# The order of softmax work within a pair of steps: both maxima first, and both exponentials one slot later

**Profile.** How to read it: one execution, slowest core, us unless ns; L and a number is a source line. 1 busy time by engine, 2 the same in 40 slices (tenths; PEclk the granted TensorE clock), 3 DMA queues, 4 the chain that set the end, 5 groups by cost and what they waited for, 6 DMA issues and landing times.

```text
span 1299.4 us, 36482 instructions
## 1 busy us (share of the span) xinstructions
PE 1196.6 (92%) x12288; PEld 975.5 (75%) x12288; DVE 1116.7 (86%) x1828; ACT 951.8 (73%) x1755; POOL 1068.3 (82%) x1429
## 2 busy tenths in 40 slices
PE   5899999999999999867799999999999999999985
PEld 3788788888888888765577777777777777777764
DVE  3899999999999999947888888888888888888873
ACT  3677677777777777645688878888887877787762
POOL 1688877777777777687999999999999999999962
PEclk8899999999999999989999999999999999999998
DMA  5100000000000000002111111212112121111110
GB/s 151 35 14 13 14 14 14 10 12 12 12 12 12 12 8 10 14 5 54 35 45 45 44 44 43 53 38 50 44 49 52 44 54 43 49 48 49 44 32 25
DMA packets 87051, 44.14 MB, mean 34 GB/s; under 512 B 43908, under 2 KB 80176, under 8 KB 86960
## 3 DMA queue, kind: packets, MB, share of 16 engines
q1 hardware_dynamic: 86960, 42.95, 12.9%
HBM read 19.86 MB, written 6.29 MB: 20 GB/s over the span
## 4 chain that ended last, share of the span: by engine, by line
POOL 39%; DVE 19%; PE 19%; issue 19%; ACT 1%; POOLq 1%; DVEq 1%; ACTq 0%
POOL probs L662 10%; POOL rnorm L725 7%; POOL kT L714 6%; POOL probs L775 3%; PE bank L1556 3%; DVE mx L1112 3%; POOL kT L728 3%; DVE sums L1101 2%; DVE fmx L1315 2%; PE bank L1591 2%; PE bank L1517 2%; PE bank L1535 2%; PE bank L1417 2%; DVE f_sum L1298 2%; DVE qT L1198 2%
## 5 line engine op out<-in xcount | busy, mean ns | idle before, releaser
L662 POOL TENSOR_TENSOR probs<-probs,coef 128x1024 f32<-128x1024 f32 x128 | 240.8, 1903 | 5.0
L725 POOL TENSOR_TENSOR rnorm<-norm,halves 128x8 f32<-128x8 f32 x128 | 214.1, 1672 | 10.7
L862 ACT ACTIVATE probs<-probs 128x1024 f32<-128x1024 f32 x128 | 135.3, 1057 | 58.8 <-DVE probs L1118 56.8
L1112 DVE TENSOR_REDUCE mx<-bank 128x16 f32<-128x1024 f32 x128 | 155.7, 1216 | 17.8 <-PE bank L1417 17.3
L714 POOL TENSOR_TENSOR kT<-qT 128x512 f32<-128x512 f32 x128 | 163.6, 1278 | 7.2 <-DVE qT L1198 7.2
L1118 DVE TENSOR_TENSOR probs<-bank,mx 128x1024 f32<-128x1024 f32 x128 | 156.5, 1222 | 6.4
L1101 DVE TENSOR_REDUCE sums<-probs 128x16 f32<-128x1024 f32 x128 | 154.1, 1213 | 2.1 <-ACT probs L862 2.0
L1401 PE MATMUL bank<-ident,probs 128*128 128x128 f32 x1024 | 140.1, 280 | 8.6 <-ACT wT L856 5.1
L728 POOL TENSOR_TENSOR kT<-kT,rnorm 128x512 f32<-128x512 f32 x128 | 133.4, 1042 | 10.0
L856 ACT ACTIVATE wT<-bank 128x512 f32<-128x512 f32 x256 | 136.9, 587 | 0.9 <-PE bank L1401 0.9
L1401 PEld LDWEIGHTS bank<-ident,probs 128*128 128x128 f32 x1024 | 113.3, 142 | 28.7 <-issue 15.1
(11 more groups left out here) (133 smaller groups left out, 3061.7 us busy)
## 6 DMA issues: line engine op xcount, KB each, us to landing
probs<-f_v SPq DMA_DIRECT2D x96, 128.0 KB, 2.3
res<-stage_x SPq DMA_DIRECT2D x48, 128.0 KB, 3.7
xn<-in_x SPq DMA_DIRECT2D x16, 128.0 KB, 2.2
xr<-in_x SPq DMA_DIRECT2D x16, 128.0 KB, 2.1
stage_x<-xo SPq DMA_DIRECT2D x32, 64.0 KB, 1.6
hn<-stage_x SPq DMA_DIRECT2D x32, 64.0 KB
mn<-mid SPq DMA_DIRECT2D x64, 32.0 KB
stage_x<-yo SPq DMA_DIRECT2D x16, 128.0 KB, 2.1
```

The source lines that it names most:

```text
L662: nc.gpsimd.tensor_tensor(out=e[:, :, :, :], in0=e[:, :, :, :], in1=coef[r % 2][:, 2, A_REP * at:A_REP * (at + 1), :].unsqueeze(3).broadca ...
L725: nc.gpsimd.tensor_tensor(out=rnorm[:, at], in0=norm2[:, 1, at], in1=halves[:, 0:F_HEADS], op=ALU.pow).then_inc(rnorm_set, 1)
L862: nc.scalar.activation(e[:, :, :, :], e[:, :, :, :], ACT.Exp).then_inc(exp_done, 1)
L1112: nc.vector.tensor_reduce(mx[s % 2][:, :, :], score_pair(s), AX.X, ALU.max).then_inc(max_set, 1)
```

**Starting point.**

- time, median of 3 runs: 1297.5 us (1297.39 to 1300.35)
- the profiled execution's own time: 1301.19 us
- its span: 1299.4 us
- granted TensorE clock, mean: 0.982
- busy, 30 to 560 us (first attention): PE 506.62, VectorE 501.09, ScalarE 387.43, GpSimd 393.34 of 530 us

**Task.**

```python
# x: (16, 256, 128); NH 16, NKV 4, HD 64, SPLIT 64
h = dynamic_conv(x, ...)                       # gate from the mean of x, 3 taps per channel
q, k, v = heads(h @ w_q.T), heads(h @ w_k.T), heads(h @ w_v.T)
scores = einsum('bhqd,bhckd->bhcqk', q, kc) * HD ** -0.5
w = softmax(scores, axis=-1)                   # over the 64 keys of a chunk
sum_w = w.sum(axis=-1, keepdims=True)
combined = (einsum('bhcqk,bhckd->bhcqd', w, vc) * sum_w).sum(axis=2)
out = combined / (sum_w.sum(axis=2) + 1e-09)
x = layernorm(x + out @ w_o.T)
x = layernorm(x + ffn(x, ...))                 # not touched
```

**Patch.** VectorE: the second maximum of a pair moves ahead of the first subtraction. The layer norm's two operations are parted: the statistics stand between the second maximum and the first subtraction, and the aggregation, a function of its own now, after the second subtraction. ScalarE: the exponential of a pair's first step moves from the end of its slot to the next slot, behind the first weight copies; the second step's stays where it was, behind the first fill of that slot.

```diff
@@ scalar, a_body
                     if exists(turn, s, PV_LAG):
                         weights_copied(n - PV_LAG, 0)
+                    if exists(turn, s, A_GROUP):
+                        exponentials(n - 2, s - 2)
                     filled(p, A_FILLS[quarter][0][:1])
-                    if exists(turn, s, 1):
+                    if exists(turn, s, A_GROUP):
                         exponentials(n - 1, s - 1)
                     filled(p, A_FILLS[quarter][0][1:])
...
                         values_weighted(i, late)
                         values_weighted(i, late + 1)
-                    if exists(turn, s):
-                        exponentials(n, s)
@@ vector
                 dve.wait_ge(read["out"], j + 1)
                 nc.vector.bn_stats(stat[r][:, :], y[r][:, :]).then_inc(y_step, 1)
+
+            def aggregated(i, at):
+
+                j, r = A_SLOTS * i + at, at % 2
                 dve.wait_ge(y_step, 2 * j + 1)
                 dve.sem_inc(stats_waited, 1)
                 nc.vector.bn_aggr(mv[r][:, :], stat[r][:, :]).then_inc(y_step, 1)
@@ vector, a_body
                         total_inverted(j - 1, 1 - r)
                     if exists(turn, s):
-                        subtracted(n, s)
+                        maximum(n + 1, s + 1)
                     if closes:
                         statistics(i, (s - OUT_LAG) // A_KV)
+                    if exists(turn, s):
+                        subtracted(n, s)
                     if starts:
                         gate_weights(1)
                     if exists(turn, s):
-                        maximum(n + 1, s + 1)
                         subtracted(n + 1, s + 1)
+                    if closes:
+                        aggregated(i, (s - OUT_LAG) // A_KV)
```

**Predicted.** TensorE and VectorE were taken to share the pace of the first attention. 0.72 - 0.25 - 0.25 = 0.22 us per batch, 3.5 us over 16 batches, gave 1294.0 us, 8 times in 10 between 1287.5 and 1300.5 us.

**Effect.** Faster: a run takes 0.53% less time than it did.

The changed kernel takes 1290.57 us (median of 5 runs, 1290.18 to 1294.51) against 1297.53 us; the ratio is 0.9947, 95% interval [0.9929, 0.9965]. That is 7.0 us less, where 3.5 us were forecast.

The account below looks back on a forecast made before the run.

Parts of the forecast that it names:

- What is removed: First attention, VectorE: short stops between an operation and its own reader, 0.72 us per batch, 11.5 us over 16 batches.
- two of 0.16 us: VectorE's aggregation waits about 0.16 us for the layer norm's statistics, two times per batch.
- four of 0.10 us: VectorE's second subtraction starts 0.10 us after its maximum ended, counted for each of a batch's four slots.
- What is given back: First attention: part of the saving is lost again to later waits, 0.25 + 0.25 us of 0.72 us per batch.
- the second exponential: On ScalarE after first exponential and copy; VectorE's second sum loses 0.15 us in one slot, 0.10 us in another.
- the wait for the scores: VectorE's first maximum waits in about one slot per batch; there another 0.2 us saved is worth nothing, summed as 0.25.
- a slot with other VectorE work: First attention: such a slot loses nothing to the second exponential, nor does one without a copy.
- The way to slower: ScalarE's first exponential, behind weight copies, late 0.3 us in 64 slots: 19 us against 11.5 saved, about 1305 us; slower 0.19.

**Why the prediction was right in direction, and its sum too small.**

- **Main cause.** The kernel gained 7.0 us because VectorE, which has hardly an idle moment in the first attention (busy 501 of 530 us before), no longer stops between a maximum and the subtraction that reads it, nor between the layer norm's statistics and their aggregation. From a pair's first maximum to what follows its subtractions it needs 0.60 and 0.57 us less in the two slots of a batch with a layer norm, 0.25 and 0.15 us in the other two. ScalarE's later exponentials are the condition, not the source: alone they gave 1297.74 us (ratio 0.9989), with a batch every 33.41 us against 33.42 before. VectorE's new order without them gave 1341.17 us (ratio 1.032), though VectorE's stretch with a layer norm shrank there too, from 5.48 to 4.89 us, as ScalarE then sits idle for the later subtraction, ahead of weight copies that TensorE needs.
- **What is removed: mis-sized.** The prediction added the idle gaps of the trace, two of 0.16 us and four of 0.10 us, to 0.72 us per batch. The starts of the instructions show 1.57 us. The gaps were only part: the records of two independent operations in a row overlap in this trace, and those of an operation and its reader did not. Two subtractions in a row, 1.21 us each in the mean, take 2.34 us after the change; before, a maximum and its subtraction, 1.23 us each, took 2.56 us (285.99 to 288.55). A sum made of start times would have found this.
- **What is given back: mis-sized, and in another place.** The prediction charged 0.25 us per batch to the second exponential and 0.25 us to the wait for the scores (its sentence on that wait says 0.2 us, with which its own sum would be 0.27 us per batch and 4.3 us), and said that a slot with other VectorE work loses nothing. The sums' waits for exponentials came to 0.13 us per batch and the growth of the wait for the scores to 0.41 us. The slot with other work lost most: the gate's weights, three elements wide, went from 340 to 949 ns, 0.61 us per batch, because they end only when GpSimd's multiplications end. In the form of the instruction that also sums, it took 0.18 + 0.08 us, and the kernel 1283.77 us, a ratio of 0.9884 to the kernel before against the change's own 0.9947, or some 8 us more gained; TensorE's product for the gate, which had waited 7.1 us in 400 us for these weights, then hardly waited for them, so whether the time had gone through VectorE or through TensorE stays open. The same edit on the kernel before brought 0.16% only. The Trainium skill, page "SBUF — State Buffer", section "Who interferes with whom", says that such a tensor-with-scalar instruction can take the port pair that VectorE shares with GpSimd, whoever comes first keeping it for the whole instruction, and that the form that also writes out its accumulator does not; by that rule the plain form, where it takes the pair, has to wait for GpSimd and the other not, and both traces agree, 0.94 against 0.18 us.
- **The net.** 1.57 us removed less 1.15 us found again in the waits leaves 0.42 us per batch; the distance of the gate's sums gives 0.39 us, 6.2 us over 16 batches. The prediction had 0.72 - 0.50 = 0.22 us, 3.5 us: two terms too small by about the same factor (2.2 and 2.3), and a difference too small with them. That the forecast still came within 3.5 us of the time was luck: the two errors have opposite signs.
- **The way to slower did not come.** The first exponential, behind weight copies that wait for TensorE, was feared to be late by 0.3 us in every slot. After the change VectorE's waits for exponentials were 1.5 us in 400 us, 0.2 us at most each.
- **The parted layer norm carries most of what arrived.** With the aggregation directly behind the statistics, all else as changed, the kernel took 1297.78 us (ratio 0.9984 [0.9972, 0.9996], against 0.9947 [0.9929, 0.9965] with the two parted). Of the batch's two slots with a layer norm only one seems to have counted, read from the trace and not parted by a run: there a later subtraction delays the exponential, the copy of the queries behind it, and TensorE's next projection, whose waits for that copy came to 2.4 us in 400 us (0.3 us in the whole change). In the other the wait for GpSimd swallowed the difference: the gate's weights took 541 ns in place of 949.

**What to carry to other kernels.**

Between an operation and its reader on the same engine, put work that is independent of both, and size the gain by the start times, not by the idle gaps of the profile. When a producer moves later, move the consumers on an in-order engine behind work that is ready, or the change can lose more than it saves (here the kernel took 3.2% longer than before). When an engine gets faster, look at which of its small instructions now fall under another engine's long one: an instruction whose duration grows without more data can be a wait in disguise.

**What the runs showed of the hardware that was not expected.**

A VectorE instruction on three elements per partition lasted 0.94 us while GpSimd's multiplication ran, and it ended within 0.03 us of its end; so did all 14 of these instructions between 40 and 540 us. VectorE's subtractions, each of 1024 elements per partition, took 1.21 us in the mean of all 128, beside the same multiplications, no longer than before (1.22 us); the form that also sums took 0.18 us, with 0.08 us for the read of the sum. Forms with two tensor inputs were not tried for this instruction.
